# TensorE's order at the edge of two groups: the next group's first scores and the last sequence's second turn change places

## The chip, the cores and the metric

The kernel runs on one core of a Trainium2 chip. The metric is the device time of one launch in microseconds (us). The engines of the core are called here as the profile calls them: PE (TensorE matmuls), PEld (TensorE weight loads), DVE (VectorE), ACT (ScalarE), POOL (GpSimd) and SP (SyncE, which issues most DMAs).

## What is computed

64 sequences of 375 rows of 256 numbers pass a two-level wavelet low pass, which leaves T = 99 rows each. On these stands one transformer layer: layer norm, attention with 16 heads of 16 columns and rotary positions, a residual, a second layer norm, and three dense layers (512 to 1024 to 1024 to 256, with weights of +1 and -1), and a second residual.

```python
h = tok(x, h0)                                   # (64, 99, 256)
q, k, v = rope(y @ Wq.T), rope(y @ Wk.T), y @ Wv.T      # y = layernorm(h)
att = softmax(q k / sqrt(16))                    # per head
h = h + (att @ v) @ Wu.T + bu
z = layernorm(h)
a = 2 * relu(s0 * [z, -z] @ K0)
b = 2 * relu(s1 * a @ K1)
out = h + s2 * b @ K2
```

## The kernel before

The sequences are worked in 16 groups of four (GB = 4). The kernel is written engine by engine: each engine runs its own program in order and meets the others through counting semaphores (`wait_ge` before an instruction, `then_inc` behind one). All programs have the same frame, `groups` (line 244): group 0, group 1, a hardware loop over groups 2 to 13, then groups 14, 15 and a last pass 16 that only finishes the dense layers. A pass of `group(g)` runs the attention of group g, the dense layers of group g-1 between its steps, and the preparation of group g+1.

Inside a pass, the attention of sequence n = 4g+s goes through these steps:

- `scores` (line 462): 16 small matmuls, each on 32 of the 128 rows of the array, write four banks of pA. They wait for the exponentials of the sequence before (`exp_done`), and, for s = 0, for the upper halves of k (`k_high`, two ACT copies at L835) and for the layout of q by eight DMAs (`qMh_laid`, L303).
- DVE takes the maximum of each head (`top`, L1121); PE turns it and forms the transposed scores; ACT takes the exponentials (L853); `attend` (L505) multiplies them with V and puts the result into pO, which ACT copies to oU (L846).
- `o_back` (L528): PE turns oU back (first turn, four transposes into pM, L532). DVE's `norm_o` (L1132) divides by the row sums and writes o (L1137, L1141; semaphore `o_done`).
- `o_turn` (L535): PE turns o (second turn, two transposes through the helper `to_T`, so its line is L404), after a wait on `o_done`. ACT copies the upper half (`oT_copy`, L860), DVE the lower (`o_lower`, L1021; `o_low`).
- `project` (L539, matmuls at L390) multiplies with Wu after a wait on `o_low`. DVE adds the residual (L1152), and stats, centring and the second norm lead to `y2_turn` and the dense layers.

For the last sequence of a group (s = 3), the steps from `o_back` on fall into the next pass. That is the edge: the first lines of PE's `group` (lines 602 to 618). There PE has eight matmuls of `layer2` (L593) of the group before the last, `o_back`, eight more of `layer2`, then `o_turn`, then `scores(g, 0)` of the new group, then `y1_turn` (L408, again L404: the turn of the next group's normed rows, which waits for `oU_copied` and `y1_done`, ACT L761), then the next 16 matmuls of `layer2`, and `project`. In pass 1 there is no `layer2`. In pass 15 there is no `y1_turn`, and in pass 16 there are no scores. On DVE the pass begins with `norm_o`, then the lower half of q (L1116), `o_lower`, `y1_lower`, the lower half of k, the residual. PE's program runs in order: while an instruction waits, the ones behind it wait too.

Of the kernel before, what the change touches and what calls it, by code (L numbers as in the profile page):

```python
# [91 lines left out]
def build(nc, x, h0, Wq, Wk, Wv, Wu, bu, k0, k1, k2, s0, s1, s2, rope_cos, rope_sin, out):  # L92
    with ExitStack() as ctx:
# [265 lines left out]
        def _(pe):  # L359
# [99 lines left out]
            def head_rows(j):  # L459
                return slice(32 * j, 32 * j + 32)  # L460

            def scores(g, s):


                n = GB * g + s
                if s == 0:
                    if not isinstance(g, int) or g:
                        pe.wait_ge(exp_done, 2 * n)
                    pe.wait_ge(k_high, DC * (g + 1))
                    pe.wait_ge(qMh_laid, 16 * HC * (g + 1))  # L470
                else:
                    pe.wait_ge(exp_done, 2 * n)
                cols = slice(s * T, s * T + T)
                for c in range(DC):
                    for i in range(PAIR):
                        at = (PAIR * c + i) * T
                        for j in range(RT):
                            mm = pe.matmul(pA[0:T, j, at:at + T], qMh[head_rows(j), c, i, cols],
                                           kh[head_rows(j), c, cols], start=True, stop=True)
                mm.then_inc(s_done, 1)  # L480
# [54 lines left out]
            def o_turn(n):  # L535
                pe.wait_ge(o_done, n + 1)
                to_T(pM, o, T).then_inc(oT_done, 1)
# [48 lines left out]
            def layer2(f, b, c0=0, c1=C2):  # L586
                if b == 0 and c0 == 0:
                    pe.wait_ge(lo1, C2 * f + C2 - 1)
                for c in range(c0, c1):
                    if b == 0 and c == C2 - 1:  # L590
                        pe.wait_ge(lo1, C2 * f + C2)
                    for part in (a1h, a1l):
                        mm = pe.matmul(pF[b // 2][0:T, (b % 2) * D:(b % 2) * D + D], part[:, c, b * T:(b + 1) * T], w2[:, c, :],  # L593
                                       start=(c == 0 and part is a1h), stop=(c == C2 - 1 and part is a1l))
                if c1 == C2:
                    mm.then_inc(l2_done, 1)

            def group(g, attn, front, ahead, ffn):
# [7 lines left out]
                    o_back(GB * g - 1)  # L606
                if later:
                    layer2(f - 1, 0, 4, C2)
                if ffn:
                    o_turn(GB * g - 1)  # L610
                if attn:
                    scores(g, 0)
                if front:
                    if ffn:
                        pe.wait_ge(oU_copied, GB * g)
# [107 lines left out]
                if ffn and not attn:  # L723
                    for b in range(GB):
                        layer2(f, b)

            groups(pe, front0, group)

        @block.scalar
# [711 lines left out]
```

## Time and profile before

| | |
|---|---|
| median of 3 runs | 1065.46 us (1064.39 to 1066.35) |
| the profiled execution, its own time | 1065.1 us |
| span, first to last instruction | 1063.3 us |
| mean granted TensorE clock over the span | 0.984 |
| busy: PE, PEld, DVE, ACT, POOL | 991.7, 679.2, 681.3, 471.2, 248.2 us |

The span is 1.8 us shorter than the execution's own time: what lies around the span. "Busy" of PE counts an engine with any matmul under way. A row of the timeline gives start, duration, engine, line, operation, written tile and read tiles, and in brackets how long the engine was idle before it and what ended that idle time. Matmuls overlap: a row of 0.27 us is followed by the next 0.11 us later, so the distance from start to start is the price of one, and the recorded ends are modelled.

### The profile page before, as it was taken

How to read it: one execution, taken by the hardware profiler on the slowest of the kernel's cores; microseconds unless marked ns; L12 is line 12 of the kernel's file. 1: busy time of each engine (PE TensorE's matmuls, PEld its weight loads, DVE VectorE, ACT ScalarE, POOL GpSimd, SP SyncE). 2: the span in 40 equal slices, each digit the busy share in tenths (PEclk: the TensorE clock that was granted, in tenths of full speed). 3: DMA queues.
4: the chain of work that ended last, by engine and by line, in shares of the span. 5: the costliest groups of instructions: out<-in, count | busy, mean ns of one | idle time of the engine just before them, and what ended most of it. 6: DMA issues, size and time to landing. Idle time of an engine off the chain costs nothing.

```text
span 1063.3 us, 30453 instructions
## 1 busy us (share of the span) xinstructions
PE 991.7 (93%) x11166; PEld 679.2 (64%) x11166; DVE 681.3 (64%) x1619; ACT 471.2 (44%) x968; POOL 248.2 (23%) x343
## 2 busy tenths in 40 slices
PE   3557799999999999999999999999999999999998
PEld 1445467676666667666666766666676766667665
DVE  4477667666666756667665766666676666666542
ACT  2134444545444454544545454444445454444431
POOL 2322214041311313140221314032130413122000
PEclk9779899999999999999999999999999999999999
DMA  8022212212031221303031131203122120101010
GB/s 218 26 81 60 75 46 54 83 31 81 27 91 36 67 66 35 95 25 89 22 86 47 42 90 28 82 25 87 42 56 77 32 88 20 51 5 48 2 32 16
DMA packets 73229, 60.23 MB, mean 57 GB/s; under 512 B 13600, under 2 KB 73184, under 8 KB 73184
## 3 DMA queue, kind: packets, MB, share of 16 engines
q1 hardware_dynamic: 70784, 58.14, 19.3%
q10 hardware_dynamic: 2400, 1.49, 0.5%
q8 instruction: 28, 0.46, 0.2%
q14 instruction: 17, 0.14, 0.0%
HBM read 33.63 MB, written 6.49 MB: 38 GB/s over the span
## 4 chain that ended last, share of the span: by engine, by line
issue 61%; PE 17%; POOL 16%; DVE 3%; ACT 1%; POOLq 1%; DMA 0%; ACTq 0%; DVEq 0%
PE pF L581 7%; POOL turned L1360 5%; POOL h_bias L1339 4%; POOL roped L1364 4%; PE pF L593 2%; POOL rs L1328 2%; POOL rs L1333 2%; PE pF L565 1%; PE pM L390 1%; PE pM L404 1%; PE pO L524 1%; PE pA L498 1%; PE pO L390 1%; DVE mx L1121 1%; PE pO L565 1%
## 5 line engine op out<-in xcount | busy, mean ns | idle before, releaser
L581 PE MATMUL pF<-a0h,w 128*128 128x396 f16 x1024 | 339.5, 332 | 0.0
L581 PE MATMUL pF<-a0l,w 128*128 128x396 f16 x1024 | 337.3, 329 | 0.0
L581 PEld LDWEIGHTS pF<-a0h,w 128*128 128x128 f16 x1024 | 99.2, 97 | 74.6 <-issue 11.5
L1333 POOL TENSOR_TENSOR rs<-ve,half 99x1 f32<-99x1 f32 x64 | 35.0, 547 | 427.2 <-DVE ve L1161 427.2
L581 PEld LDWEIGHTS pF<-a0l,w 128*128 128x128 f16 x1024 | 99.8, 98 | 54.2
L853 ACT ACTIVATE ET<-pA,back 99x792 f32<-99x792 f32 x128 | 110.8, 916 | 27.9 <-PE pA L501 27.9
L1177 DVE SCALAR_TENSOR_TENSOR a1l<-pF,a1h 128x396 f16<-128x396 f32 x128 | 72.6, 567 | 72.2 <-ACT a1h L879 70.8
L593 PE MATMUL pF<-w,a1h 128*99 128x256 f16 x512 | 118.5, 275 | 0.0
L593 PE MATMUL pF<-w,a1l 128*99 128x256 f16 x512 | 117.3, 272 | 0.0
L879 ACT ACTIVATE a1h<-pF 128x396 f16<-128x396 f32 x128 | 63.6, 497 | 118.2 <-PE pF L581 118.2
L1121 DVE TENSOR_REDUCE mx<-pA 99x16 f32<-99x1584 f32 x64 | 115.1, 1798 | 0.8
L1328 POOL TENSOR_TENSOR rs<-ve,half 128x1 f32<-128x1 f32 x64 | 35.1, 548 | 241.4 <-DVE ve L1030 226.1
L1360 POOL TENSOR_TENSOR turned<-turned,sinT 128x396 f32<-128x396 f32 x64 | 61.3, 958 | 87.1 <-DVE turned L1104 87.1
L593 PEld LDWEIGHTS pF<-w,a1h 128*99 128x99 f16 x512 | 64.1, 125 | 7.6 <-issue 6.0
L768 ACT ACTIVATE y<-h,nb,rs 99x256 f32<-99x256 f32 x64 | 38.4, 600 | 67.7 <-DVE nb L1167 67.7
L1152 DVE SCALAR_TENSOR_TENSOR h<-pM,back,h_bias 99x256 f32<-99x256 f32 x64 | 30.7, 480 | 58.1 <-PE pM L390 58.0
L1364 POOL TENSOR_TENSOR roped<-roped,turned 128x396 f32<-128x396 f32 x64 | 65.7, 1026 | 5.0
L593 PEld LDWEIGHTS pF<-w,a1l 128*99 128x99 f16 x512 | 64.2, 125 | 0.0
L785 ACT COPY V<-pO 99x256 f32<-99x256 f32 x60 | 22.3, 372 | 89.7 <-PE pO L390 86.5
L524 PE MATMUL pO<-ET,V 99*32 99x99 f32 x2048 | 57.0, 251 | 0.3 <-issue 0.2
L524 PEld LDWEIGHTS pO<-ET,V 99*32 99x32 f32 x2048 | 42.9, 109 | 20.4 <-issue 20.2
L404 PE MATMUL pM<-ident,y 99*128 99x99 f32 (+1 forms) x136 | 26.4, 277 | 27.2 <-DVE y1l L1015 11.7
(177 smaller groups left out, 2044.1 us busy)
## 6 DMA issues: line engine op xcount, KB each, us to landing
X<-in_x_dram SPq DMA_DIRECT2D x128, 128.0 KB, 2.2
X<-in_x_dram SPq DMA_DIRECT2D x64, 112.0 KB, 2.0
h_prev<-h SPq DMA_DIRECT2D x64, 99.0 KB
out_dram<-ob SPq DMA_DIRECT2D x64, 99.0 KB
X<-in_x_dram SPq DMA_DIRECT2D x64, 96.0 KB, 2.1
h_tok<-h_blk SPq DMA_DIRECT2D x192, 25.0 KB
qMl<-ql SPq DMA_DIRECT2D x128, 24.8 KB, 1.9
qMh<-qh SPq DMA_DIRECT2D x124, 24.8 KB, 1.9
```

The source lines that it names most:

```text
L524: mm = pe.matmul(pO[32 * j:32 * j + 32, q * T:(q + 1) * T], V[0:T, s, q * QH + j, :], ET[0:T, PAIR * (q % 2) + j // PAIR, at:at + T], star ...
L581: mm = pe.matmul(pF[m % 2][:, 0:N], w1[:, c, m * 128:(m + 1) * 128], part[:, c, :], start=(c == 0 and part is a0h), stop=(c == C1 - 1 and ...
L593: mm = pe.matmul(pF[b // 2][0:T, (b % 2) * D:(b % 2) * D + D], part[:, c, b * T:(b + 1) * T], w2[:, c, :], start=(c == 0 and part is a1h), ...
L853: nc.scalar.activation(ET[0:T, half, :], pA[0:T, half, 0:BW], ACT.Exp, scale=back[0:T, 0:1]).then_inc(exp_done, 1)
L879: nc.scalar.activation(a1h[:, m, :], pF[m % 2][:, 0:N], ACT.Relu).then_inc(hi1, 1)
L1121: nc.vector.tensor_reduce(mx[0:T, :].rearrange("p (j i) -> p j i", j=RT)[:, :, 0:BH], pA[0:T, :, 0:BW].rearrange("p j (i t) -> p j i t", i ...
L1177: nc.vector.scalar_tensor_tensor(al[:, m, :], p[:, 0:N], 0.0, ah[:, m, :], ALU.max, ALU.subtract).then_inc(lo, 1)
L1328: nc.gpsimd.tensor_tensor(rs1[:, :], ve1[:, :], half[:, :], ALU.pow).then_inc(rstd1, 1)
L1333: nc.gpsimd.tensor_tensor(rs2[0:T, :], ve2[0:T, :], half[0:T, :], ALU.pow).then_inc(rstd2, 1)
L1339: nc.gpsimd.tensor_tensor(h_bias[0:T, s, :], h_tok[0:T, s, :], bu_b[0:T, :], ALU.add).then_inc(hb_done, 1)
L1360: nc.gpsimd.tensor_tensor(tv, tv, sinT[:, i % 2, :].unsqueeze(1).to_broadcast([128, GB, T]), ALU.mult).then_inc(sin_done, 1)
L1364: nc.gpsimd.tensor_tensor(roped[:, i, :], roped[:, i, :], turned[:, i, :], ALU.add).then_inc(rk_done if i < 2 else rq_done, 1)
```

## The change

In PE's `group` the call of `scores(g, 0)` and that of `o_turn(GB * g - 1)` change places. Passes 1 to 15 have both calls; in pass 0 and pass 16 only one of them runs and nothing differs. No instruction is added or taken away, no wait is added to or taken from any instruction, and the other engines' programs are the same.

```diff
                 if later:
                     layer2(f - 1, 0, 4, C2)
+                if attn:
+                    scores(g, 0)
                 if ffn:
                     o_turn(GB * g - 1)
-                if attn:
-                    scores(g, 0)
                 if front:
                     if ffn:
                         pe.wait_ge(oU_copied, GB * g)
                     else:
                         pe.wait_ge(h_copied, GB * g + GB + 1)
                     y1_turn(GB * g + GB)
```

## Rows read from the trace of the kernel before

**Rows 1.** Window in the loop: length, busy us of PE, PEld, DVE, ACT, POOL, clock, DMA.
```profile
165.00:905.00 740.00, 729.20 (x8392) 498.69 (x8390) 494.88 (x1192) 353.99 (x730) 185.38 (x247) 1.00 0.20 58
```

**Rows 2.** Waits of TensorE from 165 to 960 us: engine, line, releaser, total us, times, longest.
```profile
PE pM L404 <- DVE o L1141: 7.1, 13, 0.6
```

**Rows 3.** Timeline of one edge (group 5): start us, us, engine, line, operation, count, [idle before].
```profile
355.77 0.27 PE L593 MATMUL pF<-w,a1l 128*99 128x256 f16 x1
...
356.14 0.42 DVE L1141 TENSOR_TENSOR o<-pM,rden 99x256 f32<-99x256 f32 x1
...
356.62 0.39 PE L404 MATMUL pM<-ident,o 99*128 99x99 f32 x2 [0.58 <-DVE o L1141]
...
356.94 0.40 PE L478 MATMUL pA<-kh,qMh 32*99 32x99 f16 x16
...
357.27 0.44 PE L404 MATMUL pO<-ident,y 128*128 128x128 f32 x2
```

**Rows 4.** Timeline of TensorE: transposed scores behind full-height matmuls; a second turn in pass 16.
```profile
444.50 0.27 PE L390 MATMUL pO<-wTl,y1h 128*99 128x256 f16 x1
444.70 0.29 PE L498 MATMUL pA<-qMh,kh 32*99 32x198 f16 x4
...
1018.33 0.39 PE L404 MATMUL pM<-ident,o 99*128 99x99 f32 x2
1018.56 0.27 PE L593 MATMUL pF<-w,a1h 128*99 128x256 f16 x1
```

**Rows 5.** Timeline, the same edge: what the scores wait for; landings of qMh (min/median/max).
```profile
348.28 5.19 SPq L303 DMA_DIRECT2D qMh<-qh  x8
...
354.18 1.10 ACT L835 CAST kh<-roped 128x396 f16<-128x396 f32 x2
...
DMA to landing us min/median/max: 1.9/1.9/3.4
```

**Rows 6.** Timeline, the same edge: what the work behind the scores waits for.
```profile
355.51 0.60 ACT L761 ACTIVATE y<-h_blk,nb,rs 128x256 f32<-128x256 f32 x1 [0.24 <-DVE nb L1036]
...
357.48 0.36 DVE L1021 TENSOR_TENSOR ol<-pM,oh 128x198 f16<-128x198 f32 x1
...
359.29 0.27 PE L390 MATMUL pM<-wTh,oh 128*99 128x256 f16 x1
...
360.33 0.48 DVE L1152 SCALAR_TENSOR_TENSOR h<-pM,back,h_bias 99x256 f32<-99x256 f32 x1 [1.30 <-PE pM L390]
```

**Rows 7.** Timeline of TensorE at the edges of groups 2, 14 and 15.
```profile
172.95 0.27 PE L593 MATMUL pF<-w,a1l 128*99 128x256 f16 x1
173.52 0.39 PE L404 MATMUL pM<-ident,o 99*128 99x99 f32 x2 [0.30 <-DVE o L1141]
...
905.56 0.39 PE L404 MATMUL pM<-ident,o 99*128 99x99 f32 x2 [0.27 <-DVE o L1141]
...
965.80 0.27 PE L593 MATMUL pF<-w,a1l 128*99 128x256 f16 x1
966.01 0.39 PE L404 MATMUL pM<-ident,o 99*128 99x99 f32 x2
...
966.66 0.31 PE L593 MATMUL pF<-w,a1h 128*99 128x256 f16 x1
```

**Rows 8.** Timeline of the edge of group 1; last, a window there (columns of Rows 1).
```profile
106.14 5.70 SPq L303 DMA_DIRECT2D qMh<-qh  x8
...
112.55 0.52 ACT L835 CAST kh<-roped 128x396 f16<-128x396 f32 x1 [1.30 <-POOL roped L1364]
...
113.95 0.59 PE L404 MATMUL pM<-ident,o 99*128 99x99 f32 x2 [2.32 <-DVE o L1141]
...
114.94 0.36 DVE L1021 TENSOR_TENSOR ol<-pM,oh 128x198 f16<-128x198 f32 x1
...
115.47 0.42 PE L390 MATMUL pM<-wTh,oh 128*99 128x256 f16 x1
...
114.00:116.00 2.00, 2.00 (x23) 1.58 (x24) 1.22 (x3) 0.60 (x2) 0.00 (x0) 0.50 0.50 151
```

## The prediction

> **What bounds the kernel now.** I read the page first, for shares: TensorE (PE) is busy for 93% of the span and no other engine for more than 64%. Then the windows, to see where the missing 7% lie: in the stretch that lies wholly in the loop, PE is busy for 729.2 of 740 us at a granted clock of 1.00, its higher level of 2.4 GHz [rows 1]. So the loop is bound by PE's queue, and a gain there must be time in which PE stands still. Then the waits of PE alone over the same groups: there is a single entry, the second turn waiting for DVE's o, 13 times and 0.6 us at the longest [rows 2]. Thirteen is the number of passes 2 to 14: once in each, at the edge. Last the timeline of one edge, pass 5 [rows 3]; passes 3 to 13 have the same distances within 0.05 us, passes 2 and 14 stand below. The reader is to see an empty place: the last matmul ahead of the second turn starts at 355.77, the second turn at 356.62, 0.06 us after DVE has ended o (356.14 + 0.42). Behind it, the scores (356.94) and the turn of the normed rows (357.27) follow with no wait of their own. From start to start that is 0.85 us, of which the row counts 0.58 as idle, behind the recorded end of the last matmul.
>
> **What the change does there.** It adds and removes no instruction. It moves the 16 matmuls of the first scores, their weight loads and their three waits from behind the stalled instruction to ahead of it. No DMA is issued or moved past: all this is in PE's queue, and SP's and POOL's programs are untouched. The second turn itself can't start earlier, since o isn't done earlier; the scores are to fill the empty place.
>
> *The place that the scores need.* In the trace of before no scores of this form follow a `layer2` matmul. The nearest is the transposed scores, also on 32 rows each, behind full-height matmuls of the same width: 444.70 - 444.50 = 0.20 us from the last full matmul to the first small one [rows 4]. The scores then hold PE for 357.27 - 356.94 = 0.33 us [rows 3]. They would end their turn at 355.77 + 0.20 + 0.33 = 356.30, and the second turn starts as before at 356.62. The cover is 0.32 us wide at the usual edge.
>
> *What is saved behind it.* Before, from the second turn to the turn of the normed rows: 357.27 - 356.62 = 0.65 us. After, the second turn is followed at once by a full-height instruction. Pass 16, which has no scores, shows this: 1018.56 - 1018.33 = 0.23 us [rows 4]. So 0.65 - 0.23 = 0.42 us are saved in each pass. The row behind in pass 16 is an f16 matmul and not another transpose, so I bound the term: at the least the 0.33 us of the scores alone (if the switch to the next transposes costs as much as that to the small tiles), at the most 0.65 - 0.20 = 0.45 us (if the next follows as fast as small tiles follow a full matmul). I take 0.42, for the row in pass 16 is the same instruction in the same state, behind a wait for o.
>
> *Passes 2 and 14* have the narrowest cover. In pass 2 the scores would end at 172.95 + 0.53 = 173.48, the second turn starts at 173.52. In pass 14 the second turn starts 0.27 + 0.27 = 0.54 us after the start of the last matmul (the idle time and one matmul), against 0.53 needed [rows 7]. Both just fit, so they count in full: 13 x 0.42 = 5.46 us.
>
> *A rule against it.* At 357.27 a full-height matmul starts although the scores' recorded end is 356.94 + 0.40 = 357.34 [rows 3]: its weights went in while small tiles were still under way, as recorded. The Trainium skill, "TensorE: Matmul & The Clock Gate", section "The mechanism", says that a weight load overlaps matmuls in flight only where its row group differs or the background weight buffer is free. If the full-height second turn had to wait for the recorded end of the scores, it would start 0.07 us later wherever the cover is narrower than that, in passes 2, 14 and 15, and the sum would be 0.2 us less. The row speaks for no such delay.
>
> *Pass 15* has almost no empty place: the last matmul at 965.80, the second turn at 966.01, the next `layer2` matmul at 966.66. After: scores from 966.00, second turn at 966.33, next matmul at 966.56. This saves 0.10 us, and the second turn is 0.32 us later [rows 7].
>
> *Pass 1* has no `layer2`, and the place is 2.32 us wide, but here PE follows a chain and isn't the bound. The scores need k (112.55 + 0.52 = 113.07) and q's layout. The eight DMAs are issued by 106.14 + 5.70 = 111.84, and the usual landing is 1.9 us after its issue [rows 5, 8]: 113.7 at the latest, rather earlier, as the last begins before that. The granted clock is 0.50 at this place, 1.2 GHz, after PE had stood still; the scores' place is then about 0.5 us. So the second turn stays at 113.95 or starts up to 0.3 us later. Its chain goes on to `project`, which waits for o's lower half, done at 114.94 + 0.36 = 115.30, for DVE makes q's lower half first; `project` was at 115.47 and can gain 0.1 us. Bounds: 0.3 us lost; 1 us gained, should PE's earlier work bring the clock back sooner for the 23 matmuls that the two microseconds behind hold at the lower level [rows 8]. I take 0.1.
>
> *The wait that moves.* The scores' three waits now stand ahead of the second turn, of ACT's `oT_copy`, of `project` and of the residual. What they wait for must be there at 355.97. The exponentials were already needed by `attend` before the edge. k's upper half ends at 354.18 + 1.10 = 355.28. The last of q's eight DMAs begins about 5.19 / 8 = 0.65 us before 353.47, at 352.8, and lands at 354.7, with the longest landing on record at 356.2 [rows 5]. So nothing waits as a rule.
>
> *What is late next.* All that hangs on PE's earlier work moves with it; to check are the waits that hang on what doesn't move. The turn of the normed rows would come at 356.62 + 0.23 = 356.85; its y1 ends at 355.51 + 0.60 = 356.11. `project` would come at 359.29 - 0.42 = 358.87; o's lower half ends at 357.48 + 0.36 = 357.84. DVE then has stood idle for 1.30 us before the residual, waiting for PE, so it starts the new pass in step with PE [rows 6]. Of these waits none has less than 0.7 us to spare.
>
> **Sum.** 5.46 + 0.10 + 0.10 = 5.7 us. From the profiled execution's own time, 1065.1 us (its span 1063.3 and 1.8 around it), that is 1059.4 us. The median of the runs before is 1065.46, which would give 1059.8. I say 1059.7. With 0.33 us a pass and a loss in pass 1 the gain is 4.1 us (1061.4 from the median); with 0.45 and the clock in pass 1 it is 6.9 us (1058.6).
>
> **Rivals.**
> (1) *The time comes back later in the pass.* The path from o to the second norm and `y2_turn` starts at the second turn, which doesn't move. If it, and not PE, set the pace of the dense layers, PE would wait there for what it gained: about 0 to 2 us gained, 1063.5 to 1065.5. For: in pass 1, with little PE work, PE stands still for 2.32 us on such a path [rows 8]. Against: 1.0 us to spare at `project`, DVE's idle 1.30 us at the residual, and no other PE wait in thirteen passes.
> (2) *The scores block the second turn.* Their inputs come late, and the second turn waits behind them with all of its chain. It decides at 355.97 + 0.32 + 0.42 = 356.71: if the scores can't start by then, the pass is longer than before, by as much as they are later. k has 1.4 us to that point, q's layout 2.0 at the usual landing and 0.5 at the longest. If the layout landed 5 us after the last issue, at 357.8, each of 13 passes would lose 1.1 us: 1065.5 + 14 = 1079.5. Against: the median landing equals the shortest, 1.9.
> (3) *Nothing moves.* PE's queue already fills the empty place with what stands behind the stalled turn. Then 1065.5. Against: no scores are recorded before 356.94, after the turn.
>
> **How the numbers follow.** A measurement of this kernel can tell about 0.2%, 2.1 us, from no change. The forecast (3 to 7 us gained) has 0.83, rival 1 0.10, rival 2 0.04, rival 3 0.03. Rival 1 falls within 0.2%, or just beyond it; rival 3 within. So faster 0.85, same 0.11, slower 0.04. The range reaches from the largest gain to a gain of 3 us, with 0.4 us at the lower end for the spread of the runs: 1058.2 to 1062.5.
>
> **What would show it.** In the profile after: at an edge the scores 0.20 us behind the last `layer2` matmul, then a remaining idle time of about 0.3 us that DVE's o ends, the second turn still 0.06 us behind o, and the turn of the normed rows 0.23 us behind it. The distance from edge to edge, before (356.62 - 173.52) / 3 = 61.03 us [rows 3, 7], would be 60.6. PE's waits for o in passes 2 to 14 fall from 7.1 us to about 2. I am wrong if PE's list of waits has a new entry in the loop (k, qMh, y2), if the scores start later than 0.3 us behind the last matmul, or if the second turn is followed only after 0.33 us.

## The result, and the profile after

| | before | after |
|---|---|---|
| median | 1065.78 us (1064.39 to 1067.03, 6 runs) | 1059.97 us (1058.22 to 1062.02, 6 runs) |
| ratio after / before, 95% interval | | 0.9945 (0.9933 to 0.9956) |
| profiled execution, its own time | 1065.1 us | 1060.0 us |
| span | 1063.3 us | 1058.2 us |
| busy: PE, DVE | 991.7, 681.3 us | 995.2, 680.2 us |

The changed kernel is 5.8 us faster, 4.7 to 7.1 us by the interval. 1059.7 was forecast, and 5.7 us of gain.

The first fence is of the kernel after: the window in the loop (length, busy time of PE, PEld, DVE, ACT and POOL with counts, granted clock, DMA share, GB/s), and PE's waits from 165 to 960 us (total, times, longest), as in [rows 1, 2].

```profile
165.00:905.00 740.00, 733.18 (x8455) 503.47 (x8454) 498.07 (x1202) 355.02 (x733) 186.42 (x248) 1.00 0.20 58
...
PE pM L404 <- DVE o L1141: 2.7, 10, 0.3
PE pM L404 <- ACT y L768: 0.7, 1, 0.7
```

The idle time ahead of the second turn has shrunk from 7.1 us in 13 passes to 2.7 us in 10 (about 2 were forecast, though the prediction's own 0.3 us at an edge makes about 3). The second entry is no new one: it is `y2_turn` of pass 15, which waited 0.7 us before as well, behind the end of that window. No wait for k or for the second norm has come up in the loop. PE is busy for 4.0 us more of the same 740.

q's layout did come late, by a little, in one pass of each of the two profiles of the changed kernel (the second is e_after_again below). In the first it is pass 5, too short for the list of waits; in the second it is pass 4, with an entry of its own. First the rows of pass 5, then the entry:

```profile
355.62 0.27 PE L593 MATMUL pF<-w,a1l 128*99 128x256 f16 x1
...
355.94 0.40 PE L478 MATMUL pA<-kh,qMh 32*99 32x99 f16 x16
...
356.43 0.39 PE L404 MATMUL pM<-ident,o 99*128 99x99 f32 x2
```

```profile
PE pA L478 <- DMA qMh<-qh: 0.2, 1, 0.2
```

In these two passes the longest landing of q's layout took 3.2 and 3.3 us, where 1.9 is usual, and the scores started 0.32 and 0.43 us behind the last `layer2` matmul instead of 0.20. It cost nothing: DVE ended o at 356.37 in the first and at 296.03 in the second, and the second turn started 0.06 us behind it in both. The empty place was wide enough to hold the delay as well.

A usual edge, that of pass 6, in the timeline of the kernel after, to be held against [rows 3]:

```profile
416.12 0.27 PE L593 MATMUL pF<-w,a1l 128*99 128x256 f16 x1
416.32 0.40 PE L478 MATMUL pA<-kh,qMh 32*99 32x99 f16 x16
...
416.49 0.42 DVE L1141 TENSOR_TENSOR o<-pM,rden 99x256 f32<-99x256 f32 x1
...
416.97 0.39 PE L404 MATMUL pM<-ident,o 99*128 99x99 f32 x2 [0.25 <-DVE o L1141]
417.19 0.38 PE L404 MATMUL pO<-ident,y 128*128 128x128 f32 x2
417.42 0.27 PE L593 MATMUL pF<-w,a1h 128*99 128x256 f16 x1
```

The scores start 0.20 us behind the last `layer2` matmul, the second turn still 0.06 us behind DVE's o (416.49 + 0.42 = 416.91), and the turn of the normed rows 0.22 us behind that. From the last `layer2` matmul ahead of the second turn to the first one behind it are now 417.42 - 416.12 = 1.30 us. Before it was 1.77 us: 355.77 to 357.54, with this row of the kernel before behind the last of [rows 3]:

```profile
357.54 0.27 PE L593 MATMUL pF<-w,a1h 128*99 128x256 f16 x1
```

So 0.47 us are saved at the edge, where 0.42 was forecast.

To take the loop apart from the start of the kernel I use one distance for all kernels below: from the first `layer2` matmul of pass 2 to that of pass 15. It holds 13 edges, 2 to 14.

| kernel | pass 2 at | pass 15 at | between | a usual pass |
|---|---|---|---|---|
| before | 170.83 | 963.69 | 792.86 | 61.03 |
| after | 172.04 | 958.69 | 786.65 | 60.55 |
| after, second profile | 172.22 | 958.90 | 786.68 | 60.55 |
| turns together | 172.54 | 965.23 | 792.69 | 61.02 |
| layer2 as filling | 173.52 | 963.53 | 790.01 | 60.80 |
| normed rows too | 172.95 | 957.57 | 784.62 | 60.33 |
| normed rows too, second profile | 171.77 | 955.99 | 784.22 | 60.33 |
| scores before the first turn | 176.75 | 973.60 | 796.85 | 61.24 |
| late q, order of before | 174.50 | 978.36 | 803.86 | 61.93 |
| late q, changed order | 175.03 | 987.72 | 812.69 | 62.10 or 63.75 |

Between the two edges the change gains 792.86 - 786.65 = 6.2 us, 0.48 in each of 13 passes.

### The profile page after: what moved, and what is told of

Read it like the earlier page. It is cut to its first block, busy times and chain, and to the rows that moved or that the text cites. A ratio compares the mean times of both kernels' runs of the same rounds, so it can differ in the third digit from the quotient of the medians.

```text
span 1058.2 us, 30453 instructions
## 1 busy us (share of the span) xinstructions
PE 995.2 (94%) x11166; PEld 682.3 (64%) x11166; DVE 680.2 (64%) x1619; ACT 470.3 (44%) x968; POOL 248.3 (23%) x343
## 4 chain that ended last, share of the span: by engine, by line
issue 56%; PE 23%; POOL 15%; DVE 3%; ACT 1%; POOLq 1%; DMA 0%; ACTq 0%; DVEq 0%
PE pF L581 9%; POOL turned L1360 5%; POOL h_bias L1339 3%; POOL roped L1364 3%; PE pF L593 3%; POOL rs L1328 2%; POOL rs L1333 2%; PE pF L565 1%; PE pM L390 1%; PE pO L524 1%; PE pO L390 1%; PE pM L404 1%; PE pA L498 1%; PE pO L565 1%; PE pM L565 1%
## 5 line engine op out<-in xcount | busy, mean ns | idle before, releaser
L593 PE MATMUL pF<-w,a1h 128*99 128x256 f16 x512 | 118.4, 275 | 0.0
L593 PE MATMUL pF<-w,a1l 128*99 128x256 f16 x512 | 117.3, 272 | 0.0
L593 PEld LDWEIGHTS pF<-w,a1h 128*99 128x99 f16 x512 | 64.0, 125 | 7.6 <-issue 6.0
L593 PEld LDWEIGHTS pF<-w,a1l 128*99 128x99 f16 x512 | 64.2, 125 | 0.0
```

## The experiments

**Only the order, nothing put ahead of the second turn** (e_turns_together): does the gain come from filling the empty place, or from fewer changes between small and full tiles?

```diff
                 if ffn:
                     o_turn(GB * g - 1)
-                if attn:
-                    scores(g, 0)
                 if front:
                     ...
                     y1_turn(GB * g + GB)
+                if attn:
+                    scores(g, 0)
                 if later:
                     layer2(f - 1, 1)
```

> Order at the edge: second turn, turn of the normed rows, scores. Nothing is put ahead of the stalled second turn; only the scores no longer stand between the two turns. Theory (the gain comes from filling the empty place ahead of the second turn): behind the second turn 0.23 us to the turn of the normed rows, 0.32 to the scores, 0.33 to the next matmul, 0.88 in all against 0.92 before, so 0.04 us a pass and about 1065.2 us. Rival (the gain beyond the 0.33 us of the scores, 0.15 us a pass, comes from fewer changes between small and full tiles): 0.77 us behind the second turn and about 1063.8 us.

Measured: 1065.79 us beside 1065.72 of before, ratio 1.000 (0.999 to 1.001), and 0.01 us a pass, where the theory had 0.04 and the rival 0.15. One edge in its timeline of PE:

```profile
418.46 0.27 PE L593 MATMUL pF<-w,a1l 128*99 128x256 f16 x1
419.33 0.39 PE L404 MATMUL pM<-ident,o 99*128 99x99 f32 x2 [0.60 <-DVE o L1141]
419.56 0.38 PE L404 MATMUL pO<-ident,y 128*128 128x128 f32 x2
419.87 0.40 PE L478 MATMUL pA<-kh,qMh 32*99 32x99 f16 x16
420.19 0.31 PE L593 MATMUL pF<-w,a1h 128*99 128x256 f16 x1
420.34 0.27 PE L593 MATMUL pF<-w,a1l 128*99 128x256 f16 x1
```

The two turns follow each other in 0.23 us here as well, and still nothing is gained: the change to the small tiles costs the turn of the normed rows 0.31 us now, and the first full matmul behind the scores takes 0.15 instead of 0.11. The scores carry the price of both changes with them wherever they stand. Of the 0.47 us that the change saves, 0.33 are the scores' own place and 0.14 are these two changes; all of it is saved because all of it now lies in the empty place.

**Other work into the empty place** (e_fill_by_layer2), in the order of before:

```diff
+                if later:
+                    layer2(f - 1, 1, 0, 1)
                 if ffn:
                     o_turn(GB * g - 1)
                 if attn:
                     scores(g, 0)
                 ...
                 if later:
-                    layer2(f - 1, 1)
+                    layer2(f - 1, 1, 1, C2)
```

> The order of before, but the first two matmuls of the next stretch of layer2 stand ahead of the second turn, in place of the scores. Theory (any work put into the empty place gains its own price, and no more): 2 x 0.11 = 0.22 us in each of the passes 2 to 14, the idle time ahead of the second turn falls from 0.60 to 0.38, and 13 x 0.22 = 2.8 us are gained: 1063.0 us. Rival (the gain is that of the small tiles' place alone): the distance between edges stays 61.03 us and the time 1065.8.

Measured: 1063.23 us beside 1065.72, ratio 0.9968 (0.9953 to 0.9984), and 792.86 - 790.01 = 2.85 us between the edges where 2.8 was expected. Its edge and its waits of PE (165 to 960 us; L1143 is L1141 of the kernel before):

```profile
418.84 0.27 PE L593 MATMUL pF<-w,a1l 128*99 128x256 f16 x1
419.49 0.39 PE L404 MATMUL pM<-ident,o 99*128 99x99 f32 x2 [0.37 <-DVE o L1143]
...
PE pM L404 <- DVE o L1143: 4.1, 11, 0.4
```

Two plain matmuls in the empty place gain their 0.22 us a pass. So the gain is the PE time that is put there, for scores and for plain matmuls alike.

**The turn of the normed rows as well** (e_y1_too, and again beside the changed kernel as e_y1_too_again and e_after_again): is what is left of the place good for more?

```diff
                 if attn:
                     scores(g, 0)
-                if ffn:
-                    o_turn(GB * g - 1)
                 if front:
                     ...
                     y1_turn(GB * g + GB)
+                if ffn:
+                    o_turn(GB * g - 1)
```

> The changed kernel, and the turn of the normed rows moves ahead of the second turn as well. Theory: in passes 3 to 13 the idle time of 0.25 to 0.30 us that is left holds the 0.22 us of this turn; its y1 ends 0.5 us before the second turn starts, and PE comes to it 0.32 us before that start. The distance between edges falls from 60.55 to 60.33 us, 11 x 0.22 = 2.4 us in all: 1057.5 us. In passes 2 and 14 nothing is left to fill: 0.0 us there. Rival (the turn waits for y1 and holds the second turn up): a new wait of PE for ACT's y in the list, and 1060 us or more.

> The changed kernel once more, beside the next one and for a second profile of its start. From the edge of pass 2 to that of pass 15: 786.6 us as in its first profile, within 0.1. Theory (its start scatters by the clock that is granted between 60 and 130 us): the edge of pass 2 lies anywhere between 171 and 174 us.

> The turn of the normed rows ahead of the second turn too, now beside the changed kernel: 784.6 us from the edge of pass 2 to that of pass 15, so 2.0 us less than the changed kernel there and in the median.

Measured: 1058.62 us (ratio to before 0.9933, 0.9913 to 0.9954). In the second comparison 1058.44 us against 1060.10 of the changed kernel and 1066.44 of before, ratios to before 0.9931 (0.9915 to 0.9947) and 0.9942 (0.9925 to 0.9959). The two intervals overlap, so the times alone don't part these two kernels; the traces do, with 786.68 - 784.22 = 2.5 us between the edges (2.0 expected). An edge of e_y1_too_again, and all of PE's waits from 165 to 960 us:

```profile
415.15 0.27 PE L593 MATMUL pF<-w,a1l 128*99 128x256 f16 x1
415.36 0.40 PE L478 MATMUL pA<-kh,qMh 32*99 32x99 f16 x16
415.68 0.44 PE L404 MATMUL pO<-ident,y 128*128 128x128 f32 x2
416.01 0.39 PE L404 MATMUL pM<-ident,o 99*128 99x99 f32 x2
...
PE pM L404 <- ACT y L768: 0.7, 1, 0.7
```

No row at the edge has a wait, and no wait for o is left in the loop's list. Between the edges this kernel is the shortest of the three, and its median is the lowest in the second comparison, though the medians alone don't show it to be faster than the changed kernel. In its first profile one pass waited 0.4 us for q's layout, and that pass took 60.70 us instead of 60.33: with the empty place filled, a late landing is paid at once.

**The scores one step further ahead** (e_scores_before_o_back): is it enough that they stand ahead of the second turn?

```diff
+                if attn:
+                    scores(g, 0)
                 if ffn:
                     pe.wait_ge(y2_lo, GB * g - 1)
                     o_back(GB * g - 1)
                 if later:
                     layer2(f - 1, 0, 4, C2)
-                if attn:
-                    scores(g, 0)
                 if ffn:
                     o_turn(GB * g - 1)
```

> The first scores stand ahead of the first turn, 1.3 us earlier than in the changed kernel. Theory (the gain hangs on the place, and the scores block what stands behind them): PE waits for k's upper half, whose copy ends 0.7 us behind the place where the scores could start; the first turn starts 1.1 us later, o with it by 0.5 us, as DVE then comes to it without its own delay, and the second turn 0.5 us later than before. From edge to edge 61.05 us, no gain against before: about 1066 us. PE's list has a new wait for k, 0.7 us in 13 passes. Rival (it is enough that the scores stand ahead of the second turn): 1060 us.

Measured: 1075.15 us, ratio 1.0077 (1.0055 to 1.0099): slower than before by 9 us, where no change was expected. One edge in its timeline, and its waits of PE (165 to 960 us):

```profile
363.03 0.40 PE L478 MATMUL pA<-kh,qMh 32*99 32x99 f16 x16 [0.69 <-ACT kh L835]
363.35 0.68 PE L532 MATMUL pM<-ident,oU 128*99 128x128 f32 x4
363.87 0.27 PE L593 MATMUL pF<-w,a1h 128*99 128x256 f16 x1
...
364.93 0.39 PE L404 MATMUL pM<-ident,o 99*128 99x99 f32 x2
...
PE pA L478 <- ACT kh L835: 8.2, 12, 0.7
PE pA L478 <- DMA qMh<-qh: 1.4, 1, 1.4
```

The wait for k is there as expected, 0.7 us in 12 passes, and the rival (1060 us) falls: it isn't enough that the scores stand ahead of the second turn. But two things were left out. A pass is 0.21 us longer than before and not 0.02: o comes later behind the first turn than I had worked out. Up to 0.08 us of that can be the first turn's four transposes, which take 363.87 - 363.35 = 0.52 us behind the small tiles and 0.44 in the kernel before (last section); the rest I did not resolve. And pass 1 was not counted: its k is late by 2.9 us at this place, and the granted clock from 120 to 140 us is then 0.75 on average, where the kernel before has 1.00; pass 2 begins 5.9 us later than in the kernel before. The first is 796.85 - 792.86 = 4.0 us between the edges, with the one late landing of 1.4 us in it. The 5.9 us come on top, of which up to 2.7 us are the scatter of the start (below). The row of pass 1:

```profile
114.86 0.59 PE L478 MATMUL pA<-kh,qMh 32*99 32x99 f16 x16 [2.92 <-ACT kh L835]
```

**What if the scores' inputs come late** (e_late_q_before, e_late_q_after): rival 2 made true. In both kernels SP issues half of the layout of q behind the four loads of X; only PE's order differs. Their lines from 315 on stand two lower than in the kernel before (L595 is L593 there).

```diff
             def next_rows(g, s, lay=False):
                 ...
                     load_x(n, s)
+                if lay:
+                    lay_high(g, range(HC // 2, HC))
 ...
                     sp.wait_ge(st_done, GB * g + GB)
-                    lay_high(g + 1)
+                    lay_high(g + 1, range(HC // 2) if ahead else range(HC))
                 if ahead:
-                    next_rows(g + 1, 0)
+                    next_rows(g + 1, 0, True)
```

> The order of before, with the upper half of q laid out later: SP issues four of its eight DMAs, then the four loads of X, then the other four, so that the last lands at about 357.8 on the clock of the edge of before, 1.9 us behind the place where the changed kernel starts its scores. Both theories: the second turn starts as before, the scores 0.9 us later; from the edge of pass 2 to that of pass 15, 792.9 + 12 x 0.86 = 803.2 us (pass 14 has no loads to wait for).

> The same late layout with the changed order. Theory (rival 2 of the prediction is a real price, it only isn't paid in the changed kernel): the scores hold the second turn up until 358.1, and behind them come 0.23 + 0.22 us instead of 0.27, so each of 12 passes is 0.18 us longer than with the order of before, and 1.04 us longer than the kernel before; from edge to edge 803.2 + 12 x 0.18 - 0.4 = 805.0 us, and the changed order is then the slower one by 1.8 us. Against it (the order is better at any lateness): 801 us or less.

Measured: 1078.77 us with the order of before and 1089.04 us with the changed one, ratios to the kernel before 1.0117 (1.0094 to 1.0140) and 1.0213 (1.0191 to 1.0235). The waits of PE (165 to 960 us), first of e_late_q_before, then of e_late_q_after:

```profile
PE pA L480 <- DMA qMh<-qh: 10.2, 12, 1.1
PE pM L406 <- DVE o L1143: 7.1, 13, 0.6
```

```profile
PE pA L480 <- DMA qMh<-qh: 22.3, 12, 2.7
```

With the order of before the two waits stand one behind the other, and PE does the second turn between them. With the changed order the second turn stands behind the scores, and the whole wait is one. Between the edges the order of before takes 803.86 us (803.2 expected). The changed one takes 812.69 us, where 805.0 was expected. Its usual pass fits, 62.10 against 61.93: 0.17 us longer, 0.18 expected. But four of the twelve passes are longer still, three of them by another 1.65 us. Such a pass in the trace of e_late_q_after (PE's rows, then two windows), and below it, about as far behind the start of its pass as the second of these windows, one of a pass that isn't longer:

```profile
554.05 0.40 PE L480 MATMUL pA<-kh,qMh 32*99 32x99 f16 x16 [1.81 <-DMA qMh<-qh]
554.37 0.39 PE L406 MATMUL pM<-ident,o 99*128 99x99 f32 x2
...
556.37 0.42 PE L595 MATMUL pF<-w,a1l 128*99 128x256 f16 x1
556.59 0.42 PE L595 MATMUL pF<-w,a1h 128*99 128x256 f16 x1
...
552.00:554.00 2.00, 0.24 (x3) 0.00 (x0) 1.64 (x4) 0.31 (x1) 0.00 (x0) 1.00 0.18 38
...
556.00:558.00 2.00, 2.00 (x11) 1.96 (x10) 0.34 (x1) 0.00 (x0) 0.00 (x0) 0.50 0.09 22
```

```profile
620.00:622.00 2.00, 2.00 (x21) 2.00 (x20) 0.71 (x3) 0.00 (x0) 0.00 (x0) 1.00 0.11 25
```

Behind a wait of 1.8 us the granted clock (the last column but two) falls to 0.50, 1.2 GHz, in some passes, and the matmuls come every 0.22 us instead of 0.11. Four such falls, one of them behind a wait of 2.7 us that is 0.9 us longer than the others, are 4 x 1.65 + 0.9 = 7.5 us of the 812.69 - 805.0 = 7.7 us by which the expectation was missed.

So the verdict of the change turns with the lateness of q: on time, the changed order gains 0.48 us a pass; with a landing 1.9 us too late it loses to the order of before, by 0.17 us a pass in the queue and more by the clock. At which lateness between these two it turns was not measured.

## Why the prediction was right

**What bounds the loop.** Right. The only wait in the loop was that for o, and work moved ahead of it came out of the whole pass: 0.48 us a pass by the scores, 0.22 us by two matmuls, 0.22 us more by the turn of the normed rows.

**The place that the scores need.** Right: 0.20 us behind the last matmul, as the transposed scores had shown, and 0.33 us to the end of their place. The narrow edges came out as worked out, too: in passes 2 and 14 they just fit. Rows of pass 2, of pass 14 and of pass 15 after the change, where [rows 7] has those of before:

```profile
174.35 0.40 PE L478 MATMUL pA<-kh,qMh 32*99 32x99 f16 x16
174.72 0.39 PE L404 MATMUL pM<-ident,o 99*128 99x99 f32 x2
...
900.52 0.27 PE L593 MATMUL pF<-w,a1l 128*99 128x256 f16 x1
...
901.04 0.39 PE L404 MATMUL pM<-ident,o 99*128 99x99 f32 x2
...
960.81 0.27 PE L593 MATMUL pF<-w,a1l 128*99 128x256 f16 x1
...
961.57 0.27 PE L593 MATMUL pF<-w,a1h 128*99 128x256 f16 x1
```

In pass 14 the second turn starts 901.04 - 900.52 = 0.52 us behind the last matmul, 0.54 before: it isn't delayed. In pass 2 it starts at 174.72, ahead of the recorded end of the scores, 174.35 + 0.40 = 174.75. The Trainium skill ("TensorE: Matmul & The Clock Gate", section "The mechanism") says that a weight load is pulled ahead of matmuls in flight when it goes to a row group that doesn't conflict or to the background weight buffer. The 0.2 us that a wait for the recorded end would have cost in passes 2, 14 and 15 did not show; the recorded ends are modelled, so the 0.03 us alone don't show that the weights went in during the scores. In pass 15 the stretch falls from 0.86 to 961.57 - 960.81 = 0.76 us, the 0.10 us of the sum.

**What is saved behind it.** The term was too small. 0.42 us counted the second turn's way to the next instruction (0.65 to 0.23); measured it is 0.65 to 0.22. Left out was the row behind: the turn of the normed rows took 357.54 - 357.27 = 0.27 us behind the scores and takes 417.42 - 417.19 = 0.23 us behind another turn. A change between tile forms is also paid in the rows of the next instruction, and I had stopped at its start. The 0.47 us lie above the 0.45 that the prediction gave as the most a pass can save, for that bound stopped at the same place. 13 passes gain 6.2 us instead of 5.5.

**Pass 1.** Right in its place; what follows it is open. In the first profile the scores waited for k, in the second for q's layout (the last row below), which had landings of up to 2.8 us there. `project` still waits for o's lower half:

```profile
112.78 0.59 PE L478 MATMUL pA<-kh,qMh 32*99 32x99 f16 x16 [1.56 <-ACT kh L835]
113.56 0.59 PE L404 MATMUL pM<-ident,o 99*128 99x99 f32 x2 [0.19 <-ACT y L761]
...
114.96 0.45 PE L390 MATMUL pM<-wTh,oh 128*99 128x256 f16 x1 [0.39 <-DVE ol L1021]
```

```profile
114.84 0.59 PE L478 MATMUL pA<-kh,qMh 32*99 32x99 f16 x16 [1.76 <-DMA qMh<-qh]
```

The row of the second turn names ACT's y, but DVE's o ended at 113.08 + 0.42 = 113.50, and the turn starts 0.06 us behind it, as before; in the second profile it does so too, at 115.43. The scores did not delay it. From the second turn to `project` it is 1.40 us in both profiles, 1.52 before [rows 8]: the 0.1 us of the sum. But pass 2 begins at 172.04 and not at 170.83. Windows further on show a difference of the clock, first of the kernel after, then of the kernel before:

```profile
121.00:124.00 3.00, 3.00 (x11) 1.43 (x12) 1.85 (x7) 1.00 (x2) 1.24 (x2) 0.57 0.33 104
```

```profile
121.00:124.00 3.00, 2.59 (x16) 1.53 (x17) 2.68 (x9) 1.37 (x3) 1.20 (x2) 1.00 0.19 44
```

The clock is at 0.57 in this profile of after and was at 1.00 before. In the second profile of the changed kernel it is 1.00 there and low a little earlier (0.58 from 118 to 121 us, 0.84 in the kernel before). It need not be the change: the kernel with `layer2` as filling, whose pass 1 is that of before, has 0.75 and begins pass 2 at 173.52, 2.7 us later than the kernel before. The start scatters, and the granted clock with it. The one profile of the kernel before has the earliest pass 2 of all in the table, so whether the changed order costs anything in pass 1 isn't shown.

**The sum.** 6.2 us in passes 2 to 14, 0.1 in pass 15 and 0.1 in pass 1 are 6.4 us. In the profiled executions the start gives back 1.2 us, and 5.1 are left; in the medians it is 5.8, and in the second comparison 1066.44 - 1060.10 = 6.3 us. So that the first median came out within 0.3 us of the forecast is partly luck: a term that was 0.7 us too small, and a start that scatters by more than that. The interval, 4.7 to 7.1 us, holds both 5.7 and 6.4.

**What is late next, and the rivals.** Rival 1 didn't come: no wait behind the edge is new. Rival 3 didn't come: the scores are recorded ahead of the turn. Rival 2 didn't come as a price, but two of the prediction's signs of being wrong did: scores later than 0.3 us behind the last matmul, in one pass of each profile, and an entry for qMh, in the second. The prediction had reckoned the longest landing as 0.23 us behind the scores' place, and pass 4 of the second profile was late by 0.43 - 0.20 = 0.23 us; the cover of 0.32 us held it. The price of rival 2 is borne out by the late layout: it reckoned 1.1 us a pass with a landing at 357.8, and a usual pass of e_late_q_after is 62.10 - 61.03 = 1.07 us longer than before. Its point of decision itself was not tried.

## What to carry to other kernels

Where one engine bounds a loop and its list of waits has one entry, find the work behind that wait that doesn't need it, and put it ahead: here it gained its own price, up to the width of the wait. Price the moved block with the changes of form on both sides of it, down to the end of the next instruction. Before moving, take the time at which each input of the moved block is there: an instruction that waits holds up all behind it, and two short waits with work between them can be cheaper than one long one.

## What the runs showed of the hardware that was not expected

Behind a single wait of PE of 1.8 us the granted clock fell to 0.50 for about 3 us in 3 of the 10 passes of e_late_q_after with such a wait, and each of the three was 1.65 us longer; behind the one wait of 2.7 us it fell too, and behind the one of 1.4 us it did not. Behind two waits of about 0.6 and 0.8 us with one turn between them it never fell in 12 passes of e_late_q_before, whose window in the loop stayed at 1.00. What decides in which passes it falls was not found.

Full-height transposes were slower behind small tiles: in e_scores_before_o_back the first turn's four take 0.52 us from start to the next matmul behind the scores, where the kernel before had 355.01 - 354.57 = 0.44 us behind full matmuls:

```profile
354.57 0.60 PE L532 MATMUL pM<-ident,oU 128*99 128x128 f32 x4
355.01 0.27 PE L593 MATMUL pF<-w,a1h 128*99 128x256 f16 x1
```
